# Layer norm sums on two column halves of the array, brought to all partitions by ScalarE, and another order of the calls

**Trace summary.** One profiled execution on the slowest core, in us unless ns is written; L12 is line 12 of the kernel. 1 busy time (PEld: TensorE's weight loads), 2 busy tenths in 40 slices (PEclk: granted clock), 3 DMA queues, 4 the chain that ended last, 5 costly groups with the idle time before them and its releaser, 6 DMA issues.

```text
span 832.0 us, 27209 instructions
## 1 busy us (share of the span) xinstructions
PE 790.7 (95%) x12292; PEld 492.6 (59%) x12292; DVE 721.3 (87%) x892; ACT 514.8 (62%) x831; POOL 189.4 (23%) x100
## 2 busy tenths in 40 slices
PE   4999998999999999999999999999999999999895
PEld 4995454675556555765566555665566555764671
DVE  3799998889988999799998999799988999695675
ACT  1356444765586666756586667656686668465746
POOL 3113204023411152022311251024301341013010
PEclk9999999999999999999999999999999999999888
DMA  9405230000720043100720053001620012001013
GB/s 305 109 5 99 44 62 2 4 3 2 153 53 3 2 99 67 43 2 15 140 53 3 2 121 71 17 2 42 114 53 2 2 52 54 3 2 52 22 33 101
DMA packets 133597, 41.78 MB, mean 50 GB/s; under 512 B 133145, under 2 KB 133226, under 8 KB 133226
## 3 DMA queue, kind: packets, MB, share of 16 engines
q1 hardware_dynamic: 132248, 40.01, 21.2%
q10 hardware_dynamic: 1234, 0.04, 0.1%
HBM read 23.27 MB, written 16.78 MB: 48 GB/s over the span
## 4 chain that ended last, share of the span: by engine, by line
PE 59%; DVE 24%; issue 7%; ACT 7%; DMA 1%; POOL 1%; DVEq 0%; SPq 0%; ACTq 0%
PE cv L454 32%; PE wk L495 7%; PE pcomp L622 5%; DVE tg L1345 3%; PE ms L535 3%; DVE Z L1253 3%; PE wk L514 3%; PE wk L548 3%; DVE R L1116 3%; DVE V L1203 2%; DVE XT L1234 2%; DVE R L1124 2%; DVE Z L1244 2%; PE wk L473 1%; ACT tg L788 1%
## 5 line engine op out<-in xcount | busy, mean ns | idle before, releaser
L454 PE MATMUL cv<-V,W 128*32 128x496 f16 (+6 forms) x7840 | 429.9, 374 | 3.1 <-DVE V L1203 2.2
L454 PEld LDWEIGHTS cv<-V,W 128*32 128x32 f16 (+1 forms) x7840 | 198.7, 96 | 198.0 <-issue 11.5
L329 POOL TENSOR_TENSOR R<-raw 128x1152 f32<-128x1152 f32 x32 | 100.1, 3127 | 229.9 <-DVE V L1203 98.5
L757 ACT ACTIVATE V<-R,sc 128x1024 f16<-128x1024 f32 (+1 forms) x88 | 111.2, 1280 | 57.6 <-PE cv L454 47.0
L1203 DVE SCALAR_TENSOR_TENSOR V<-R,sc,V 128x1024 f16<-128x1024 f32 (+1 forms) x88 | 123.5, 1411 | 5.9 <-ACT V L757 5.7
L514 PE MATMUL wk<-band,XT 128*128 128x224 f16 (+1 forms) x900 | 95.9, 267 | 1.4 <-DVE band L1330 1.4
L514 PEld LDWEIGHTS wk<-band,XT 128*128 128x128 f16 x900 | 77.6, 99 | 23.0 <-issue 5.1
L495 PEld LDWEIGHTS wk<-AT,sel 128*128 128x128 f16 x2368 | 73.6, 100 | 18.7 <-issue 16.6
L1330 DVE TENSOR_TENSOR band<-wk,band 128x512 f16<-128x512 f32 x74 | 51.0, 690 | 35.3 <-ACT band L814 34.9
L495 PE MATMUL wk<-AT,sel 128*128 128x16 f16 x2368 | 78.7, 192 | 1.1 <-ACT AT L1051 1.1
L814 ACT CAST band<-wk 128x512 f16<-128x512 f32 x74 | 43.1, 582 | 46.0 <-PE wk L495 45.0
(11 more groups left out here) (174 smaller groups left out, 942.1 us busy)
## 6 DMA issues: line engine op xcount, KB each, us to landing
raw<-in_x_dram SPq DMA_DIRECT2D x16, 1024.0 KB, 11.5
out_dram<-o SPq DMA_DIRECT2D x28, 512.0 KB, 4.0
w1raw<-in_L_conv_w_dram SPq DMA_DIRECT2D x2, 3136.0 KB, 16.7
out_dram<-o SPq DMA_DIRECT2D x8, 256.0 KB, 3.4
cm<-in_L_conv_Cmat_dram ACTq DMA_DIRECT2D x1, 32.0 KB, 8.7
dcol<-in_L_conv_D_dram ACTq DMA_DIRECT2D x2, 0.5 KB, 9.7
lnw<-in_L_conv_ln_w_dram ACTq DMA_DIRECT2D x2, 0.5 KB, 7.1
lnb<-in_L_conv_ln_b_dram ACTq DMA_DIRECT2D x2, 0.5 KB, 6.9
```

Source lines behind the costliest of these rows:

```text
L329: nc.gpsimd.tensor_tensor(R[buffer][:, :, :, :], rows_of(par, j + 2), rows_of(par, j), ALU.subtract).then_inc(pool_rows, 1)
L454: ins = pe.matmul(to.rearrange("p (w t c) -> p w t c", w=2, c=COLS)[:, :, :, c0:c1], W[:, ws, h * K7 + v, k0:k1], slot(n, a)[:, low, :, t0 ...
L757: nc.scalar.activation(v_array(n, a, 0), array(a), ACT.Identity, scale=sc[:, par, 3:4]).then_inc(vhi, 1)
```

**Timings so far.**

| what | value |
| --- | --- |
| median of 3 runs | 835.5 us (835.04 to 835.57) |
| profiled execution | 833.81 us, span 832.0 us |
| TensorE matmul busy | 790.7 us (95%) |
| TensorE weight load busy | 492.6 us (59%) |
| VectorE busy | 721.3 us (87%) |
| ScalarE busy | 514.8 us (62%) |
| GpSimd busy | 189.4 us (23%) |
| chain that ended last | PE 59%, DVE 24%, issue 7%, ACT 7% |
| mean granted TensorE clock | 0.988 |

**Reference program.**

```python
k = conv(x, w1, padding 6, dilation 2) + b1          # 256 -> 128 channels
k = conv1x1(k, w2) + b2                              # 128 -> 49
attn = softmax(k, axis=1)
xp = pad(x, 6)
shifts = stack([xp[:, :, 2*u:2*u+64, 2*v:2*v+64] for u in range(7) for v in range(7)], axis=1)
x = einsum('bkchw,bkhw->bchw', shifts, attn)

s = A @ s + Bvec                                     # scan over T = 64 columns
y = gelu((states @ Cmat).T[None, :, None, :] + x * D[None, :, None, None])
o = x + y                                            # channels last
mu, var = mean(o, -1), var(o, -1)
o = (o - mu) * rsqrt(var + 1e-5) * ln_w + ln_b
```

**Patch.** A sum is now two matmuls with 64 columns of the matrix of ones each. The first takes pixels 0 to 511 and is put on array columns 0 to 63, the second takes pixels 512 to 1023 and is put on columns 64 to 127; both write bank 0 of `ms`, the first on partitions 0 to 63, the second on 64 to 127. So each sum stands on 64 partitions only. For the mean, ScalarE copies three blocks of 64 partitions x 512 pixels, so that both pixel halves stand on all 128 partitions. For the variance it takes Ln once on 128 x 512 and then Exp of four blocks of 64 x 512, three to other partitions or the other bank and one in place. VectorE waits for the copies or the Exps instead of the matmul or the one Exp. Beside that the order of the calls in the `unit` functions of TensorE, ScalarE and VectorE is another, and `table_of_ln` stands behind the first `inverse_deviation` of the unit. The first halves of the `unit` functions of ScalarE and VectorE, which are reordered too, are left out here.

```diff
--- before.py
+++ after.py
@@ -228,6 +228,7 @@
         y_done, xs_made, t_made = sem("y_done"), sem("xs_made"), sem("t_made")
         gelu_done, o_made = sem("gelu_done"), sem("o_made")
         os_made, mean_done, d_made = sem("os_made"), sem("mean_done"), sem("centred")
+        mean_spread = sem("mean_spread")
         sq_made, ss_made, var_done = sem("squared"), sem("ss_made"), sem("var_done")
 
         ln_done, rstd, normed, affine = sem("ln_done"), sem("rstd"), sem("normed"), sem("affine_done")
@@ -520,20 +521,23 @@
                         begin = False
                 ins.then_inc(y_done, 1)
 
+            def sums_of_columns():
+
+                for e in range(2):
+                    ins = pe.matmul(ms[LO * e:LO * e + LO, 0, :], ones[:, 0:LO], chs[:, e * BANK:(e + 1) * BANK],
+                                    tile_position=(0, LO * e), skip_group_check=True, start=True, stop=True)
+                return ins
+
             def mean(m, q):
                 pe.wait_ge(os_made, 2 * m + q + 1)
                 if q:
                     pe.wait_ge(normed, 4 * m + 6)
-                for e in range(2):
-                    ins = pe.matmul(ms[:, e, :], ones[:, :], chs[:, e * BANK:(e + 1) * BANK], start=True, stop=True)
-                ins.then_inc(mean_done, 1)
+                sums_of_columns().then_inc(mean_done, 1)
 
             def variance(m, q):
                 pe.wait_ge(ss_made, 2 * m + q + 1)
                 pe.wait_ge(d_made, 4 * m + 2 * q + 2)
-                for e in range(2):
-                    ins = pe.matmul(ms[:, e, :], ones[:, :], chs[:, e * BANK:(e + 1) * BANK], start=True, stop=True)
-                ins.then_inc(var_done, 1)
+                sums_of_columns().then_inc(var_done, 1)
 
             def turn_x(n, par, g, cold=False):
                 if g < 2 and not cold:
@@ -567,39 +571,37 @@
                 spread(m, 3)
                 conv(n, 22, 24)
                 spread(m, 4)
-                conv(n, 24, 25)
                 spread(m, 5)
+                conv(n, 24, 26)
                 spread(m, 6)
-                conv(n, 25, 26)
                 spread(m, 7)
+                conv(n, 26, 27)
                 spread(m, 8)
-                conv(n, 26, 27)
                 spread(m, 9)
                 conv(n, 27, 30)
                 apply(m, 0)
                 apply(m, 1)
                 apply(m, 2)
                 apply(m, 3)
-                conv(n, 30, 33)
                 apply(m, 4)
                 apply(m, 5)
+                conv(n, 30, 33)
                 apply(m, 6)
                 apply(m, 7)
                 mean(m, 0)
                 turn_x(n, par, 0)
-                conv(n, 33, 37)
                 turn_x(n, par, 1)
+                conv(n, 33, 40)
                 turn_x(n, par, 2)
-                conv(n, 37, 40)
                 turn_x(n, par, 3)
-                turn_x(n, par, 4)
                 variance(m, 0)
                 conv(n, 40, 45)
+                turn_x(n, par, 4)
+                mean(m, 1)
                 turn_x(n, par, 5)
+                conv(n, 45, 49)
                 turn_x(n, par, 6)
-                mean(m, 1)
                 turn_x(n, par, 7)
-                conv(n, 45, 49)
 
             def scan_step(j):
                 n = 1 << j
@@ -842,10 +844,26 @@
                 act.wait_ge(var_done, 2 * m + q + 1)
                 if m == 0 and q == 0:
                     act.wait_ge(s_const, 2)
-                both = ms[:].rearrange("p a b -> p (a b)")
-                nc.scalar.activation(both, both, ACT.Ln, bias=eps[:, :]).then_inc(ln_done, 1)
+                nc.scalar.activation(ms[:, 0, :], ms[:, 0, :], ACT.Ln, bias=eps[:, :]).then_inc(ln_done, 1)
                 act.wait_ge(ln_done, 2 * m + q + 1)
-                nc.scalar.activation(both, both, ACT.Exp, scale=-0.5).then_inc(rstd, 1)
+                for k, (dst, src) in enumerate(SPREAD):
+                    if k == 2:
+                        act.wait_ge(rstd, 4 * (2 * m + q) + 2)
+                    nc.scalar.activation(dst, src, ACT.Exp, scale=-0.5).then_inc(rstd, 1)
+
+                act.wait_ge(rstd, 4 * (2 * m + q) + 3)
+                nc.scalar.activation(ms[0:LO, 0, :], ms[0:LO, 0, :], ACT.Exp, scale=-0.5).then_inc(rstd, 1)
+
+
+            SPREAD = ((ms[0:LO, 1, :], ms[LO:P, 0, :]), (ms[LO:P, 1, :], ms[LO:P, 0, :]), (ms[LO:P, 0, :], ms[0:LO, 0, :]))
+
+            def spread_mean(m, q):
+                act.wait_ge(mean_done, 2 * m + q + 1)
+                for k, (dst, src) in enumerate(SPREAD):
+                    if k == 2:
+
+                        act.wait_ge(mean_spread, 3 * (2 * m + q) + 2)
+                    nc.scalar.copy(dst, src).then_inc(mean_spread, 1)
 
             def scale_shift(m, q, h):
                 act.wait_ge(normed, 4 * m + 2 * q + h + 5)
@@ -863,65 +881,66 @@
...
                 attended(m, other, 0)
                 attended(m, other, 1)
-                gelu(m, 0, 0)
+                v_high(n, par, 10)
+                sum_2(n, par)
                 attended(m, other, 2)
-                attended(m, other, 3)
                 if nxt:
                     v_high(n + 1, other, 0)
+                attended(m, other, 3)
+                gelu(m, 0, 0)
                 gelu(m, 0, 1)
                 attended(m, other, 4)
                 attended(m, other, 5)
+                gelu(m, 1, 0)
                 attended(m, other, 6)
                 attended(m, other, 7)
-                gelu(m, 1, 0)
+                spread_mean(m, 0)
                 gelu(m, 1, 1)
-                table_of_ln()
                 turned_x(n, par, 0)
+                square(m, 0, 0)
                 turned_x(n, par, 1)
-                square(m, 0, 0)
                 square(m, 0, 1)
                 turned_x(n, par, 2)
+                inverse_deviation(m, 0)
                 turned_x(n, par, 3)
-                turned_x(n, par, 4)
-                inverse_deviation(m, 0)
-                scale_shift(m, 0, 0)
                 if nxt:
                     v_high(n + 1, other, 1)
+                scale_shift(m, 0, 0)
+                turned_x(n, par, 4)
+                spread_mean(m, 1)
+                table_of_ln()
                 turned_x(n, par, 5)
-                scale_shift(m, 0, 1)
-                turned_x(n, par, 6)
                 square(m, 1, 0)
                 square(m, 1, 1)
+                turned_x(n, par, 6)
                 turned_x(n, par, 7)
+                scale_shift(m, 0, 1)
 
             def weights_high(first, last):
                 if first == 0:
@@ -1352,13 +1371,13 @@
                                         ALU.add).then_inc(o_made, 1)
 
             def centre(m, q, h):
-                dve.wait_ge(mean_done, 2 * m + q + 1)
+                dve.wait_ge(mean_spread, 3 * (2 * m + q) + 3)
                 dve.wait_ge(os_made, 2 * m + q + 1)
                 dve.wait_ge(o_made, 4 * m + 2 * q + 2)
                 nc.vector.tensor_tensor(flat(o[:, q, h]), flat(o[:, q, h]), both, ALU.subtract).then_inc(d_made, 1)
 
             def normalise(m, q, h):
-                dve.wait_ge(rstd, 2 * m + q + 1)
+                dve.wait_ge(rstd, 4 * (2 * m + q) + 4)
                 dve.wait_ge(sq_made, 4 * m + 2 * q + h + 1)
                 dve.wait_ge(d_made, 4 * m + 2 * q + h + 1)
                 nc.vector.tensor_tensor(flat(o[:, q, h]), flat(o[:, q, h]), both, ALU.mult).then_inc(normed, 1)
@@ -1366,86 +1385,88 @@
...
                 gelu_args(m, 0, 0, nxt)
                 if nxt:
-                    make_x1_plus(n + 1)
+                    logit_scales(n + 1, other)
+                v_low(n, par, 10)
+                if nxt:
+                    make_u2(n + 1, other)
+                gelu_args(m, 0, 1)
                 residual(m, 0, 0)
-                gelu_args(m, 0, 1)
+                residual(m, 0, 1)
+                gelu_args(m, 1, 0)
+                logits_2(n, par)
+                residual(m, 1, 0)
+                gelu_args(m, 1, 1)
                 logits_rows(n, True)
-                residual(m, 0, 1)
-                logits_rows(n, False)
-                v_low(n, par, 10)
-                gelu_args(m, 1, 0)
-                gelu_args(m, 1, 1)
-                residual(m, 1, 0)
                 centre(m, 0, 0)
                 residual(m, 1, 1)
+                centre(m, 0, 1)
                 turned_x_low(n, par, 0)
-                centre(m, 0, 1)
+                if nxt:
+                    make_y1_plus(n + 1)
                 turned_x_low(n, par, 1)
+                logits_rows(n, False)
                 if nxt:
-                    make_x1_minus(n + 1)
+                    make_y1_minus(n + 1)
+                logits_d(n, par)
                 turned_x_low(n, par, 2)
-                if nxt:
-                    make_u2(n + 1, other)
-                    make_y1_plus(n + 1)
+                normalise(m, 0, 0)
+                normalise(m, 0, 1)
                 turned_x_low(n, par, 3)
                 if nxt:
```

(96 more changed lines are left out.)

**Estimate beforehand.** The prediction took TensorE to bound the kernel where the change acts. From 835.5 us it took 14 us of gains and added 6 us of new TensorE waits: about 827 us, range 815 to 838.

**Outcome.** The edit saved 1.6% of the run time.

The changed kernel takes 821.2 us (median of 4 runs, 820.88 to 822.07) beside 835.3 us for the kernel before: a ratio of 0.9835 with a 95% interval of 0.9823 to 0.9848, 14.0 us less. The profiled execution took 820.88 us with a span of 819.1.

A forecast was written before the change was run, and what follows sets the result against it.

The forecast's parts named there:

- TensorE bounds the kernel: In one unit TensorE is busy 90.79 of 91.9 us, so TensorE time taken out shortens it if VectorE allows.
- One step saved in a sum: In each of 28 sums only two passes meet, saving one step of 0.46 us; 13 us counted.
- One to two us for fewer changes of work: On TensorE, fewer changes between convolution and other work gain 1 to 2 us more.
- Six us of new waits behind ScalarE: TensorE waits 0.8 us more per unit behind ScalarE's copies, Exps and table loads, 6 us in seven.
- The strongest way to the other side: Longer chains through ScalarE hold TensorE up 3 us a unit, 21 us, giving 842 us; chance of slower 0.20.

**Why the forecast's direction held and three of its sizes did not.**

**The main cause.** The changed kernel is 14.0 us faster for two reasons. The new order of the calls alone brought 7.8 us. The rest comes from the two halves of a sum running side by side on TensorE, 1.08 us for a sum instead of 1.93, less what the longer chain through ScalarE costs; and of the two orders tried only the new one lets TensorE use that time. The account goes in three steps. The new order with the old sums took 827.1 us instead of 834.9: 7.8 us gained. The long ScalarE chain put into that order, with both halves of a sum on the same columns and so without the side by side running, took 840.4: 13.3 us lost. The side by side running took it from there to 821.2: 19.2 us gained. Up to 14 x 0.41 = 5.8 us of the last two steps may be the wider Ln of the run between them (1.08 us instead of 0.66), though TensorE's wait for the normalising was only 1.6 us longer there (9.0 against 7.4). The new sums don't make the result alone: in the old order they took 843.6 us, 8.7 us more than before, about 2.6 of it from a lower granted clock in two stretches (the copies were put right behind the last `attended` and behind `turned_x` 6; other places were not tried). So the two effects alone would add up to +0.9 us, and together they brought -14.0.

**TensorE bounds the kernel: right for the unit, not for each stretch.** The forecast took TensorE time as time of the unit as long as VectorE, busy 84.7 of 91.9 us, has some to spare. Between the sum of the mean and the sum of the variance that did not hold in the old order: VectorE's chain there (arguments of the gelu, residual, centring, `turned_x_low`) set the distance of 13.37 us, and with the new sums in that order, each 0.8 us shorter, it stayed 13.37 us to the hundredth. TensorE just reached the transposes earlier and waited, 1.55 us instead of 0.86. The mean busy share of the unit could not show this; the rows of that stretch do.

**One step saved in a sum: mis-sized.** The forecast let only two of a sum's four passes meet and counted 13 us, with 26 as the upper end. All of them meet in pairs: four matmuls in 1.08 us where four on one half take 1.93. From one sum's start to what follows it is 1.01 us (368.04 to 369.05) instead of 1.82 (368.96 to 370.78, old sums in the same order), and 28 x 0.81 = 22.7 us. A little of it is lost again in the transposes next to a sum: eight of them behind it take 1.15 us to the next instruction instead of 1.04. Taken together and without idle time, the pieces around the four sums of a unit shrink from 11.68 to 8.88 us, which is 19.6 us in seven units, where 13 were counted. The Trainium skill says in "TensorE: Matmul & The Clock Gate", section "Part 3: Packing small matmuls — row/col tiling", that matmuls at different tile positions run concurrently in the array. By that rule both steps of a sum would be saved, and the trace agrees for the sum itself: 1.08 us, not the 1.98 - 0.46 = 1.52 us that one saved step would leave.

**One to two us for fewer changes of work: mis-sized.** The new order alone brought 7.8 us, 1.08 us a unit (91.87 to 90.79). Of this TensorE's idle time in a unit, 1.11 us before and 0.44 after, is 0.7; the rest is busy time (90.79 to 90.36 us), in which the fewer changes would show. That they are its cause is not shown, and over the whole execution the busy time is the same (790.7 and 791.1 us), while the idle time fell from 41.3 to 35.2 us. The order no longer sends TensorE to transposes whose buffer VectorE has not yet read: the wait for it, 5.1 us before, is 0.3. VectorE is also busy only 79.30 us in a unit instead of 84.68, which fits that less of its work meets GpSimd's additions (last section). How much each of these two gives was not tried apart.

**Six us of new waits behind ScalarE: the mechanism right in part, the size too small.** The copies, the Exps and the table loads came as forecast, 1.73 us for the copies of a mean, and loads of 1.28 us ahead of Ln, which runs while TensorE still sums, and between Ln and Exp, which does not. In the changed kernel TensorE waits 11.9 us at the sums, where 6 were counted; in the new order with the old sums no wait there is listed. Of the 11.9 us, 7.4 are at the second mean, behind ScalarE's deviation and VectorE's normalising. The other 4.5 are at the variance, for GpSimd's sums of the squares. ScalarE's copies are not what holds these up in the unit looked at: the centring starts 0.8 us after the last copy (371.70 against 370.89), and it is TensorE that arrives sooner. The profiled spans of these two kernels, 819.1 and 826.3 us, agree: 19.6 us less work and 11.9 us more waiting make 7.7, and the spans differ by 7.2. Of the 13.3 us lost without side by side running, 9.0 are TensorE's wait for the normalising, and some 3.6 are not ScalarE's but TensorE's own, in the pieces around the sums. The largest part is the table load between Ln and Exp: naming the table of both functions ahead of the first deviation, and changing nothing else, left two of the four loads of a unit, took the changed kernel to 812.8 us, 8.4 us less, and took away TensorE's 7.4 us of waiting for the normalising. The Trainium skill, in "ScalarE: Activation LUTs", section "Table sets: the hidden batching unit", has Ln followed by Exp as one load, since one set holds both. Here the trace differs: where the kernel did not name that set ahead of Ln, a load stood before Ln and another between Ln and Exp, and the measurement decides.

**The forecast as a whole.** It said 827 us, a gain of 8.5, with 815 to 838 as its range; measured were 821.2 and 14.0. The gains were counted at 14 to 15 us and are 19.6 by the traces and 7.8, the loss at 6 and is 11.9: the sizes were all too small, and it is partly luck that their errors cancelled. (These three make 15.5 us, not quite the 14.0 measured.) The strongest way to the other side, 842 us by longer chains through ScalarE, is much like what the new sums did in the old order, at 843.6 us, though there the longest wait of TensorE, 21.7 us in all, was for VectorE's reading of the transposed x.

**What to carry to other kernels.**

Time taken from the busiest engine counts only in stretches where that engine is also the last to arrive; compare the distance between two fixed instructions before and after, and if it stays the same to the hundredth, another engine sets it and the order of the calls must change with the cut. A matmul whose output columns are all alike, as in a sum by a matrix of ones, needs only half of them; two such halves can be put on two column strips if another engine has time to bring the results to the other partitions. Look at each table load of ScalarE in the timeline, and name one table that holds all functions of a chain ahead of its first one: here that brought 8.4 us beside the 14.0 of the whole change.

**What the runs showed of the hardware that was not expected.**

Two float32 matmuls of 512 columns on two column halves run fully side by side, in both passes: 1.08 us for the four passes, 1.93 us when both use the same half.

VectorE stands still behind GpSimd's additions for some instructions and not for others. In the kernel before, in its timeline:

```profile
369.94 0.69 DVE L1253 SCALAR_TENSOR_TENSOR Z<-ev,Z 128x512 f32<-128x512 f32 x1
370.10 2.74 POOL L354 TENSOR_TENSOR chs<-o 128x1024 f32<-128x1024 f32 x1 [8.66 <-DVE o L1351]
370.54 2.85 DVE L1253 SCALAR_TENSOR_TENSOR Z<-Z 128x512 f32<-128x512 f32 x1
```

An instruction of the same shape takes 0.69 us free and 2.85 us beside the addition, and ends 0.55 us behind GpSimd's addition (373.39 against 372.84). In the new order VectorE's folds from PSUM stand at that place, and they keep their time while GpSimd adds (in the changed kernel it does so from 364.64 to 367.98):

```profile
364.64 3.34 POOL L355 TENSOR_TENSOR chs<-o 128x1024 f32<-128x1024 f32 x1 [14.35 <-DVE o L1370]
365.79 0.75 DVE L1263 SCALAR_TENSOR_TENSOR ev<-cv,sc,ev 32x512 f32<-32x512 f32 x1
366.65 0.75 DVE L1263 SCALAR_TENSOR_TENSOR Z<-cv,sc,ev 128x512 f32<-128x512 f32 x1
```

VectorE is busy 35 us less with the same 892 instructions. Most of this is in three groups whose operands all lie in SBUF: `R<-raw` of 128x512 (1333 to 686 ns each, 20.8 us less), `Z<-Z` (1632 to 818 ns, 13.0 less) and `V` of 128x1024 (1411 to 1289 ns, 9.7 less). The group `Z<-ev,Z` went the other way, 685 to 1250 ns and 9.0 us more, since in the new order it meets another of GpSimd's additions:

```profile
376.74 2.45 POOL L361 TENSOR_TENSOR chs<-tg 128x1024 f32<-128x1024 f32 x1 [8.76 <-ACT tg L838]
377.56 2.19 DVE L1272 SCALAR_TENSOR_TENSOR Z<-ev,Z 128x512 f32<-128x512 f32 x1
```

That every one of the shorter instructions had met GpSimd before was not followed up. The Trainium skill, in "SBUF — State Buffer", section "SBUF: two separate sides", describes the pair of ports that VectorE and GpSimd share as an exclusive lock against VectorE instructions with two SBUF inputs; the rows above agree, 2.85 us with two SBUF operands and 0.75 us with one in PSUM.
